# Pair 1's decays as products with diagonal rate tiles and one long exponential, with a reordered front and two guard tiles of the last pair in PSUM

## The diff under test

- Pair 1's decays: GpSimd makes six 128x128 tiles with A on the diagonal (in the memory of the attention's key tile). TensorE multiplies delta by them into pair 1's state tile, in twelve products of up to 190 columns, and ScalarE takes one exponential over the 1140 columns in place of six of 190.
- The loads: 14 of the constants' columns for 96 partitions come ahead of the weights of q and k, the other 66 behind them; w_in comes ahead of f_out.
- The front: the first q product comes ahead of the second k product, fewer warming products stand between (those between the patches are gone too); the text rows' statistics and normalization move behind the attention; ScalarE's exponential of A_log moves behind the attention's, and its sum over f_out behind the copy of the attention's output.
- f_out is rounded in two halves. The gains are scaled by no ScalarE copy any more, save g_half's; GpSimd multiplies three of the four roots by the same factor.
- The last pair: the guards of thirds 1 and 2 go to PSUM banks, GpSimd multiplies third 0 by C in place of VectorE, and VectorE's scan of third 2 comes behind the work on third 1.

The diff, cut to its core:

```diff
         tT, qT = sb("tT", [F, 2, NI]), sb("qT", [F, 2, NI])
-        kbd = sb("kbd", [F, 2, HPT, NI])
+        kbd_or_rates = sb("kbd_or_rates", [128, 2 * HPT * NI])
+        kbd = kbd_or_rates[0:F, :].rearrange("p (m h q) -> p m h q", m=2, h=HPT)
+        rate_diag = kbd_or_rates[:, 0:2 * CT * 128].rearrange("p (s m c) -> p s m c", s=2, m=CT)
         vbd = sb("vbd", [128, NB, GROUPS, 2 * (HD + 1)])
...
+        last_guard_ps = [None] + [bank(2 + m)[:, 0:2 * T] for m in (1, 2)]
...
             for k in range(KT):
                 load("patches%d" % k, patch_sb[:, k], patches[k])
-            load("const", const_sb[:, 128:208], consts[:, 128:208])
+            load("const96", const_sb[0:F, 128:142], consts[0:F, 128:142])
             load("w_k", wk_sb, w_qk[:, 1])
             load("w_q", wq_sb, w_qk[:, 0])
+            load("const", v128, consts[:, 142:208])
             load("ident", ident, consts[:, 0:128])
             load("txt", h[0:NX, 1, :], txt)
             load("w_vo", w_vo_sb[:, :, :, :], w_vo)
             load("bo", bo_row[:, :], rows[0:D].unsqueeze(0))
             load("f_in", f_in_raw[:, :], f_in.rearrange("p m n -> p (m n)"))
+            load("w_in", w_in_sb[:, :, :], w_in)
             load("f_out", f_out_raw[:, :], f_out.rearrange("p m n -> p (m n)"))
-            load("w_in", w_in_sb[:, :, :], w_in)
             load("mixer", w_mix_sb[:, :, :], w_mix)
...
+            def scaled_root(name, count, dst, src):
+
+                pool.wait_ge(sem(name + "_asked"), count)
+                link(P.tensor_tensor(dst, src, minus_half[:, :], ALU.pow))
+                P.tensor_scalar(dst, dst, UP, None, ALU.mult).then_inc(sem(name), 1)
...
+            pool.wait_ge(sem("A_ready"), 1)
+            pool.wait_ge(sem("s_ps"), 2)
+            for s in range(2):
+                for m in range(CT):
+                    state = 2 * GPSIMD_B[0] + s
+                    P.tensor_scalar(rate_diag[:, s, m, :], ident, Aneg[:, state, m:m + 1], None, ALU.mult
+                                    ).then_inc(sem("diag_ready"), 1)
...
             times_c(6)
+            pool.wait_ge(sem("guarded"), PAIRS)
+            third = out_ring[:, (PAIRS - 1) % RING, 0].rearrange("p b s l -> p (b s l)")
+            P.tensor_tensor(third, third, c_rows[:, PAIRS - 1, :], ALU.mult).then_inc(sem("c_pool"), 1)
             for i in range(2):
...
+            pool.wait_ge(sem("ld_rows"), 48)
...
-                root("root_out", i + 1, st[:, i, RMS_OUT:RMS_OUT + 1], st[:, i, ARG_OUT:ARG_OUT + 1])
+            scaled_root("root_out", 1, st[:, 0, RMS_OUT:RMS_OUT + 1], st[:, 0, ARG_OUT:ARG_OUT + 1])
+            root("root_out", 2, st[:, 1, RMS_OUT:RMS_OUT + 1], st[:, 1, ARG_OUT:ARG_OUT + 1])
...
 
-            keep_warm(4, bank(7))
+            keep_warm(2, bank(7))
             pe.wait_ge(sem("tT_ready"), 2)
             pe.wait_ge(sem("ld_w_k"), 16)
             project(wk_sb, 0, k_ps, "k_ps")
-            project(wk_sb, 1, k_ps, "k_ps")
             pe.wait_ge(sem("ld_w_q"), 16)
             project(wq_sb, 0, q_ps, "q_ps")
+            project(wk_sb, 1, k_ps, "k_ps")
...
             turn(1)
-            keep_warm(2, bank(0))
-            pe.wait_ge(sem("xnT_text"), 1)
+            keep_warm(1, bank(0))
             turn(0)
             keep_warm(2, bank(0))
             pe.wait_ge(sem("ld_w_in"), 16)
             pe.wait_ge(sem("xnT_image"), 2)
+            pe.wait_ge(sem("xnT_text"), 1)
...
+            def rates(p):
+
+                out = state_ps[p].rearrange("p (m b s l) -> p m b s l", m=CT, b=NB, s=2)
+                pe.wait_ge(sem("diag_ready"), 3 * CT)
+                for m in range(CT):
+                    for s in range(2):
+                        lhs = rate_diag[:, s, m, :]
+                        if m == 0:
+                            ins = mm(out[:, m, :, s, 1:L], lhs, delta[:, m, :, 1:L], True, True)
+                            continue
+                        for b in range(NB):
+                            at = 2 * T * m + T * b + L * s
+                            edges = [at + 1] + [512 * k for k in (1, 2) if at + 1 < 512 * k < at + L] + [at + L]
+                            for low, high in zip(edges, edges[1:]):
+                                ins = mm(state_ps[p][:, low:high], lhs, delta[:, m, b, low - at:high - at], True, True)
+                ins.then_inc(sem("duT_ps"), 1)
...
                     pe.wait_ge(sem("c_pool"), p + 1)
-                for m in range(CT):
+                for m in range(CT) if p < PAIRS - 1 else (1, 0, 2):
                     if p == PAIRS - 2:
                         pe.wait_ge(sem("c_pool"), p + 1 + m)
-                    if p == PAIRS - 1:
-                        pe.wait_ge(sem("last_guarded"), m + 1)
+                    if p == PAIRS - 1 and m == 0:
+                        pe.wait_ge(sem("c_pool"), p + CT)
+                    if p == PAIRS - 1 and m > 0:
...
             pe.wait_ge(sem("in_ready"), 1)
-            stay_warm(4)
+            stay_warm(2)
+            pe.wait_ge(sem("duT_ready"), 1)
+            rates(GPSIMD_B[0])
             pe.wait_ge(sem("guard_ready"), 1)
-            stay_warm(4)
+            stay_warm(2)
+            pe.wait_ge(sem("decay_ready"), 2)
+            stay_warm(3)
             pe.wait_ge(sem("scanned"), 1)
             stay_warm(3)
...
 
-            act.wait_ge(sem("a_log_ready"), 1)
-            A.activation(Aneg[:, :, :], Aneg[:, :, :], ACT.Exp).then_inc(sem("exp_A"), 1)
-
...
 
+            act.wait_ge(sem("a_log_ready"), 1)
+            A.activation(Aneg[:, :, :], Aneg[:, :, :], ACT.Exp).then_inc(sem("exp_A"), 1)
+            act.wait_ge(sem("pT_ps"), 2)
+            A.activation(pT[:, 1, 2], pT_ps[1][2], ACT.Copy).then_inc(sem("pT_last"), 1)
             act.wait_ge(sem("pool_set"), 1)
             abs_sums(0)
-            act.wait_ge(sem("pT_ps"), 2)
-            A.activation(pT[:, 1, 2], pT_ps[1][2], ACT.Copy).then_inc(sem("pT_last"), 1)
-            abs_sums(1)
             act.wait_ge(sem("aoT_ps"), 1)
             A.activation(aoT[:, 0, :], aoT_ps[0], ACT.Identity, bias=bv96[:, 0:1]).then_inc(sem("aoT_ready0"), 1)
+            abs_sums(1)
             abs_sums(2)
...
 
-            act.wait_ge(sem("wscale_ready"), 1)
-            A.activation(f_out_tmp[:, :], f_out_raw[:, :], ACT.Copy, scale=wscale[:, 1:2], bias=MAGIC).then_inc(sem("f_out_rounded"), 1)
+            def round_f_out(half):
+
+                c = slice(2 * D * half, 2 * D * (half + 1))
+                act.wait_ge(sem("wscale_ready"), 1)
+                A.activation(f_out_tmp[:, c], f_out_raw[:, c], ACT.Copy, scale=wscale[:, 1:2], bias=MAGIC).then_inc(sem("f_out_rounded"), 1)
+
+            round_f_out(0)
...
             tanh_z(1)
+            act.wait_ge(sem("ld_rows"), 48)
+            A.activation(g_half[:, :], g_half[:, :], ACT.Copy, scale=UP).then_inc(sem("gain_up"), 1)
             tanh_u(1)
             tanh_u(2)
             tanh_z(2)
             A.preload_act_table_set("natural_log_exp_and_others")
-            act.wait_ge(sem("ld_rows"), 48)
-            A.activation(g_half[:, :], g_half[:, :], ACT.Copy, scale=UP).then_inc(sem("gains_up"), 1)
+            round_f_out(1)
...
             abs_delta(0)
+            abs_delta(1)
             exp_delta(0)
-            abs_delta(1)
             abs_delta(2)
...
-                        act.wait_ge(sem("duT_ready"), 1)
+                        act.wait_ge(sem("duT_ps"), 2)
                     A.activation(into.rearrange("p m b s l -> p (m b s) l")[:, :, 0:1], zeros[:, :].unsqueeze(2), ACT.Copy)
+                    if p == GPSIMD_B[0]:
+                        whole = into.rearrange("p m b s l -> p (m b s) l")[:, :, 1:L]
+                        A.activation(whole, whole, ACT.Exp).then_inc(sem("decay_ready"), 1)
+                        return
                 else:
                     i = RING_DECAYS.index(p)
...
                 for m in range(CT):
+                    into = guard_ring[:, p % RING, m]
+                    if p == PAIRS - 1 and m > 0:
+                        into = last_guard_ps[m].rearrange("p (b s l) -> p b s l", b=NB, s=2)
+                        act.wait_ge(sem("guarded"), PAIRS - 1)
                     for s in range(2):
-                        ins = A.activation(guard_ring[:, p % RING, m, :, s, :], later[:, m], ACT.Tanh, bias=HALF_LN_GUARD,
+                        ins = A.activation(into[:, :, s, :], later[:, m], ACT.Tanh, bias=HALF_LN_GUARD,
                                            scale=Ahalf[:, 2 * p + s, m:m + 1])
...
                 guards(p)
-            act.wait_ge(sem("ld_rows"), 48)
-            A.activation(rows_bc[:, :], rows_bc[:, :], ACT.Copy, scale=UP).then_inc(sem("gains_up"), 1)
             A.activation(f_in_tmp[:, :], f_in_raw[:, :], ACT.Copy, scale=wscale[0:F, 0:1], bias=MAGIC).then_inc(sem("f_in_rounded"), 1)
...
                                 ).then_inc(sem("s_less_max"), 1)
-            dve.wait_ge(sem("ld_txt"), 16)
```

(93 more changed lines are left out.)

## What the kernel has to compute

```python
delta = softplus(delta @ W_dt + b_dt)
dA = jnp.einsum('bld,dn->bldn', delta, A)          # A = -exp(A_log)
dB_u = jnp.einsum('bld,bld,bln->bldn', delta, u, B)
dA_shift = jnp.concatenate([dA[:, 1:], jnp.zeros_like(dA[:, :1])], axis=1)
dA_cumsum = jnp.exp(jnp.cumsum(dA_shift[:, ::-1], axis=1)[:, ::-1])
xs = jnp.cumsum(dB_u * dA_cumsum, axis=1) / (dA_cumsum + 1e-12)
y = jnp.einsum('bldn,bln->bld', xs, C)
```

## Baseline

| | |
|---|---|
| times of two executions | 91.38 and 93.8 us, median 92.59 |
| profiled execution | 91.47 us, its span on the slowest core 89.7 us |
| spans of the 8 cores | 88.7 to 89.7 us |
| granted TensorE clock | 0.994 to 1.000 |
| TensorE matmuls busy | 78.6 us (88%) |
| VectorE busy | 66.8 us (75%) |
| ScalarE busy | 63.7 us (71%) |
| GpSimd busy | 39.1 us (44%) |
| chain that ended last, by engine | ScalarE 36%, TensorE 24%, VectorE 19%, DMA 7% |

### Its profile

One profiled execution on the slowest core, in us unless ns is written; L12 is line 12 of the kernel. 1 busy time (PEld: TensorE's weight loads), 2 busy tenths in 40 slices (PEclk: granted clock), 3 DMA queues, 4 the chain that ended last, 5 costly groups with the idle time before them and its releaser, 6 DMA issues.

```text
span 89.7 us, 1599 instructions; the slowest of 8 cores (88.7 to 89.7 us)
## 1 busy us (share of the span) xinstructions
PE 78.6 (88%) x552; PEld 69.5 (77%) x552; DVE 66.8 (75%) x136; ACT 63.7 (71%) x160; POOL 39.1 (44%) x50
## 2 busy tenths in 40 slices
PE   5996799899899997988699999399999899979970
PEld 5984777669798785867689999299999589858930
DVE  0000288855359679999999999999999977999980
ACT  5000233875597899999999999999999999276030
POOL 6100070201311013699789898988739300413300
PEclk9999999999999999999999999999999999999999
DMA  1897999999400001967880000000000000000002
GB/s 29 202 187 159 252 234 196 215 201 250 114 0 0 0 10 19 75 110 171 149 352 14 0 7 0 0 0 0 4 0 0 0 0 7 0 0 0 0 0 66
DMA packets 3677, 6.78 MB, mean 76 GB/s; under 512 B 644, under 2 KB 2742, under 8 KB 3574
## 3 DMA queue, kind: packets, MB, share of 16 engines
q1 hardware_dynamic: 3670, 6.69, 34.8%
HBM read 6.52 MB, written 0.16 MB: 75 GB/s over the span
## 4 chain that ended last, share of the span: by engine, by line
ACT 36%; PE 24%; DVE 19%; DMA 7%; issue 6%; SPq 2%; POOL 1%; DVEq 0%; ACTq 0%
PE PS L361 19%; ACT guard_ring L782 13%; ACT decay_ring L768 12%; DMA patch_sb<-in_patches_dram 7%; ACT PS L768 5%; DVE PS L1053 3%; PE PS L538 3%; DVE u_pre L944 3%; SPq L199 2%; DVE PS L1064 2%; DVE guard_ring L1072 1%; ACT L748 1%; POOL rstd L262 1%; DVE prob L903 1%; DVE smax L902 1%
## 5 line engine op out<-in xcount | busy, mean ns | idle before, releaser
L538 PE MATMUL PS<-out_ring,eighth 128*128 128x192 f32 x96 | 17.8, 331 | 1.9 <-POOL out_ring L319 1.4
L361 PE MATMUL PS<-ones 128*128 128x128 f32 x118 | 18.2, 299 | 1.0 <-DVE ones L870 1.0
L538 PEld LDWEIGHTS PS<-out_ring,eighth 128*128 128x128 f32 x96 | 15.3, 190 | 3.3 <-issue 1.6
L361 PEld LDWEIGHTS PS<-ones 128*128 128x128 f32 x118 | 16.1, 208 | 1.7 <-DVE ones L870 1.0
L782 ACT ACTIVATE guard_ring<-later,Ahalf 128x192 f32<-128x192 f32 x48 | 17.4, 441 | 0.0
L319 POOL TENSOR_TENSOR out_ring<-out_ring,c_rows 128x1152 f32<-128x1152 f32 x6 | 15.8, 2630 | 3.0 <-DVE out_ring L1086 3.0
L1053 DVE TENSOR_TENSOR_SCAN PS<-decay_ring,PS 128x1152 f32<-128x1152 f32 x5 | 12.8, 2559 | 0.3 <-ACT decay_ring L768 0.2
L768 ACT ACTIVATE decay_ring<-delta_pad,Aneg 128x190 f32<-128x190 f32 x36 | 13.0, 440 | 0.0
L361 PE MATMUL PS<-patch_sb,duT 96*128 96x192 f32 (+2 forms) x80 | 11.9, 301 | 0.7 <-DVE out_ring L1086 0.7
L361 PEld LDWEIGHTS PS<-patch_sb,duT 96*128 96x128 f32 x80 | 11.6, 191 | 0.9 <-issue 0.9
L1086 DVE SCALAR_TENSOR_TENSOR out_ring<-guard_ring,PS 128x1152 f32<-128x1152 f32 x7 | 9.5, 1355 | 0.7
(11 more groups left out here) (172 smaller groups left out, 139.2 us busy)
## 6 DMA issues: line engine op xcount, KB each, us to landing
patch_sb<-in_patches_dram SPq DMA_DIRECT2D x6, 160.0 KB, 4.5
raw_or_gate<-in_f_in_dram SPq DMA_DIRECT2D x1, 768.0 KB, 9.9
c_rows<-c_by_pair SPq DMA_DIRECT2D x1, 768.0 KB, 10.7
w_in_sb<-in_w_in_dram SPq DMA_DIRECT2D x1, 576.0 KB, 13.4
w_mix_sb<-in_w_mix_dram SPq DMA_DIRECT2D x1, 432.0 KB
f_out_raw<-in_f_out_dram SPq DMA_DIRECT2D x1, 384.0 KB, 11.5
b_rows<-b_by_pair SPq DMA_DIRECT2D x2, 192.0 KB, 6.4
c_rows<-c_by_pair SPq DMA_DIRECT2D x2, 192.0 KB, 5.8
```

What stands on the lines that cost most here:

```text
L361: return pe.matmul(o_, l_, r_, start=start, stop=stop)
L538: ins = pe.matmul(y_ps[m], eighth[:, :], out_ring[:, p % RING, m, :, s, :], start=False, stop=(p, s) == (PAIRS - 1, 1), skip_group_check=True)
```

## Measured

New time over old: 1.0276, so slower.

The change made the kernel slower: 94.61 us in the median of 11 executions (93.08 to 97.63), the kernel before 90.95 us of 10 (90.76 to 95.28). The ratio is 1.0276 with a 95% interval of 1.0235 to 1.0317, worked out from undisturbed executions alone (for the changed kernel five, 93.08 to 93.9 us); the profiled one (96.85 us) is disturbed, so its cores are read one by one.

The account below looks back on a forecast made before the run. It took the front as bound by the f_out sum's load wait and the scan stage by ScalarE: 91.4 + 1.0 + 1.2 - 0.8 = about 92.8 us, 92.6 likeliest, range 90.2 to 94.3.

Parts of the forecast that it names:

- The late f_out: In the front: f_out lands at about 21.3 us, so the image is turned at about 24.3 in place of 23.23.
- The earlier attention in the front: In the front: the earlier scores give about 0.5 us, which drowns in the delay from f_out's load; net about +1.0.
- Pair 1's decays: In the scan stage: rate products take 2.4 to 3.0 us; ScalarE ends 1.2 later, not 0.9 earlier, handed down to pair 6.
- The last pair: At the scan stage's end: one 0.55 multiplication leaves VectorE and guards in PSUM are read beside GpSimd; about -0.8 us.
- The roots' extra multiplication: GpSimd's additional multiplication for the roots: claimed to hide in waits, with no term in the forecast sum.
- the terms for the pair and for the tail: In the scan stage: +1.2 us for ScalarE's later end at pair 1, about -0.8 for the last pair.
- The front's +1.0: In the front: about 1.0 us later, as f_out's sum waits for its load and the image turn follows.

## Review

### Why the prediction was right in direction and too small in size

**The main cause of the measured outcome.** The change loads w_in ahead of f_out. The sum over f_out then waits for its load, and TensorE's queue holds the product of the weight sums ahead of the turns of the normalized rows, so TensorE stands still for 0.25 to 3.50 us (core by core in one execution). On some cores its granted clock afterwards falls to 0.50, 1.2 GHz, during the input projections, which then take up to 7.37 us in place of 4.14. Every one of the 13 executions of the changed kernel has at least one core with a mean clock below 0.99. With f_out loaded ahead of w_in again, and nothing else altered, the kernel took 90.68 us, a ratio to the kernel before of 1.0012 (0.9973 to 1.0051), where the changed kernel stands at 1.0276. With the warming products of the front put back in its stead it took 94.47 us, so they are not the cause.

**The late f_out: the wait was foreseen; its time was read off one core, and the clock was missing.** The prediction let f_out land at about 21.3 us and the image rows be turned at 24.3 on the slowest core, a plain delay of 1.0 us. In the profiled execution the sum began at 18.8 to 19.5 us on seven cores, and these turned the image rows at 21.7 to 22.4, earlier than the kernel before (22.2 to 23.2); the 21.3 came from w_in's 13.4 us on the slowest core of the kernel before, where w_in needed 10.8 to 13.1 us on the other seven. Only core 0 was as late as forecast and later: f_out at 22.09, the turn at 25.00. Against the same kernel with the loads in the old order, the first projection is later by some 1.2 us in the middle core (22.9 and 21.7) and by 4.4 on core 0. What failed besides is the step from "TensorE waits" to "and goes on as before": no term for the clock stood in the sum. With five more warming products ahead of the wait, f_out landing as late as ever, the ratio was 1.0062 (1.0001 to 1.0124), and none of the executions behind it has a core below 0.99. So 1.7 to 2.1 of the some 2.6 points go with the clock, by the medians or by the ratios, and the rest with the wait. The Trainium skill, "TensorE: Matmul & The Clock Gate", section "What's actually happening", says that the throttled state is TensorE's default and that activity releases it. Core 0 of the changed kernel agrees: after 3.50 us without a matmul its granted clock fell from 1.00 to 0.50 (26 to 32 us), and with TensorE busy it was back at 1.00 from 33 us on.

**The earlier attention in the front: forecast to drown, and it came back as soon as the loads allowed.** The prediction gave some 0.5 us for the earlier scores. With the old load order the first projection started at 21.35 to 22.07 us on all cores, in the profiled execution of the kernel before at 23.11 to 24.09. How much of that distance is the arrival of the loads in these single executions no run shows, as none changes the front alone. An estimate by difference: with the old load order the kernel takes as long as the one before (90.68 and 90.70 us), although the slower pair 1 and the faster tail together cost it 0.5 us (+1.47 and -0.98 in the traces), so the front is worth about 0.5 us.

**Pair 1's decays: right in kind, a little small in size.** The prediction let the rate products take 2.4 to 3.0 us and ScalarE be 1.2 us later in place of 0.9 earlier, handed down to pair 6. They took 3.01 us: 24 instructions, most of 95 columns and none of more than 190, need 125 ns each, and the pair input's 16 instructions of 64 to 192 columns 147 to 152 ns each, so half the columns save little. ScalarE idled 2.34 us and was 1.41 us later. That it hands this down is shown as well: from pair 0's decays to the last pair's scan it is 1.40 us longer than in the kernel with the six exponentials back. (In the kernel before, the chain of waits lies on ScalarE from 35.35 to 63.34 us, and from there on VectorE's last scans, not on ScalarE up to 66.) With the six exponentials back, on top of the old load order, the kernel took 89.13 us in place of 90.68.

**The last pair: right, and a little larger than forecast.** One multiplication moved from VectorE to GpSimd, and guards read from PSUM beside GpSimd's work, were put at -0.8 us together. From the start of its first scan to the output gate VectorE took 6.39 us before (67.28 to 73.67) and 5.40 after (67.60 to 73.00 on core 3), that is -0.99. Both reasons show in the rows: VectorE makes one multiplication of 0.55 us fewer, and the first multiplication of guards by C, beside a working GpSimd, at 0.54 us with the guards in PSUM in place of 0.96. A third reason did not stand in the prediction: VectorE's idle time ahead of the gate fell from 0.55 to 0.19 us. No run isolates these parts. The roots' extra multiplication hides: from the gate to the first output store it is 13.23 us before and 13.26 after.

**The sum.** The forecast was 91.4 + 1.0 + 1.2 - 0.8 = 92.8, taken as 92.6 us, with 0.58 on "within 2%" and 0.25 on slower by more. Measured were +2.76% in ratio, and a median of 94.61 us over 11 executions (93.08 to 97.63). By the traces, the terms for the pair and for the tail were each within 0.3 us. The front's +1.0 was not: on the five cores that kept their clock the first projection came some 0.6 us earlier than before (22.88 and 23.49 in the middle core), and their spans were 88.7 to 89.5 us, as in the kernel before (88.7 to 89.7). The missing term is the clock at half level on the slowest core. That the forecast came as near as it did is in part luck: a delay that most cores did not have stood in for a fall of the clock that was not in the sum. Within the change there is a gain, too: with its two costly parts taken out together (w_in ahead of f_out, and the rate products) the kernel took 89.13 us, a ratio of 0.9752 (0.9683 to 0.9821); the medians, 89.13 and 90.70 us, give 0.983.

### What to carry to other kernels

When a load is moved behind another, follow it to the in-order queue that waits for it, and ask what stands behind that wait and has long been ready: here a product that nobody needed soon held up the turn that everything needed. Where the engine that stands still is TensorE, price the fall of its clock as well, and for each core, since the slowest of eight sets the time. A transfer of work from a full engine to an idle one pays only if its operands are there before the full engine reaches the place: here a saving of 1.05 us turned into a loss of 1.4 us by a wait of 2.34 us.

### What the runs showed of the hardware

- Short idle stretches are enough for the clock to fall, but not on every core. In the profiled execution of the changed kernel TensorE idled 1.16 us on core 1 and 1.28 on core 6, and their projections took 4.14 us at full clock; 1.22 us on core 2 and 1.19 on core 4 were followed by the half clock, and the projections took 4.98 and 5.82 us. What decides between them no run here shows.
- On core 0 the fall came after the idle stretch, not in it: the clock was 1.00 in the whole wait (20.6 to 24.1 us), 0.89 in the stretch from 24 to 26, and 0.50 from 26 to 32, while TensorE was busy again from 24.12 on.
- f_out landed 13.8 us after its issue on core 0 and 10.4 to 11.2 us on the others, with the same program. The spread between cores of one execution is of the size of what is being tuned. The Trainium skill, "DMA: Bandwidth & Descriptors", section "Two DMAs through the same engine are not ordered", says that within one queue of one DMA engine descriptors start in order, which does not order their completion. The landings agree with the order of starts: 384 KB that were issued behind 576 KB landed last on all eight cores, by 0.7 to 2.7 us.
- Where VectorE multiplied 384 columns of guards by C, both in SBUF, while GpSimd multiplied as well, it took 0.96 us (core 1, kernel before); the two after GpSimd had ended took 0.55 us each. With the guards in PSUM the same multiplication took 0.54 us beside GpSimd (core 3, changed kernel).
- An exponential of 1140 columns in PSUM took 1.08 us, six of 190 columns 2.13 us.
